# Exponentials in pairs, gelu sessions moved, and expert weights two units later in a fused Mamba and MoE layer

**Profiler page.** How to read it: one execution, slowest core, us unless ns; L and a number is a source line. 1 busy time by engine, 2 the same in 40 slices (tenths; PEclk the granted TensorE clock), 3 DMA queues, 4 the chain that set the end, 5 groups by cost and what they waited for, 6 DMA issues and landing times.

```text
span 6607.6 us, 52615 instructions
## 1 busy us (share of the span) xinstructions
PE 5082.0 (77%) x13698; PEld 1768.6 (27%) x13698; DVE 5207.4 (79%) x5531; ACT 4186.7 (63%) x6801; POOL 3375.6 (51%) x2532
## 2 busy tenths in 40 slices
PE   4677787778777777777777777778778778777788
PEld 1122222222222222222222222222222222222223
DVE  5877788778888777887778787778877788877783
ACT  4666666666566666666665666666666666666664
POOL 3645555555555555555455555555554555554550
PEclk7788888898888888888988889888888888898889
DMA  6866666666666666666666666666666666666661
GB/s 173 234 178 181 180 193 190 185 183 185 181 188 189 182 180 180 192 187 188 179 183 186 187 186 183 179 181 193 187 188 177 179 182 195 182 188 176 185 190 33
DMA packets 365988, 1200.65 MB, mean 182 GB/s; under 512 B 69056, under 2 KB 70112, under 8 KB 365432
## 3 DMA queue, kind: packets, MB, share of 16 engines
q1 hardware_dynamic: 365688, 1197.29, 62.7%
HBM read 1113.13 MB, written 83.89 MB: 181 GB/s over the span
## 4 chain that ended last, share of the span: by engine, by line
PE 43%; ACT 23%; DVE 19%; issue 11%; DMA 3%; SPq 1%; POOL 1%; DVEq 0%; ACTq 0%; POOLq 0%
PE ga L396 28%; DVE pa L807 9%; PE gd L416 8%; ACT L700 4%; ACT L713 4%; DVE hy L776 4%; ACT pa L593 4%; ACT hc L588 3%; PE py L388 3%; DMA dd<-spill 2%; DVE za L824 2%; ACT ge L706 1%; ACT hc L571 1%; PE py L385 1%; PE ga L473 1%
## 5 line engine op out<-in xcount | busy, mean ns | idle before, releaser
L956 POOL TENSOR_TENSOR dd<-dd,bs 128x512 f32<-128x512 f32 x2048 | 2726.4, 1344 | 2032.3 <-DMA dd<-spill 1946.8
L807 DVE TENSOR_TENSOR_SCAN pa<-pa,state,dd 128x512 f32<-128x512 f32 x2048 | 2571.3, 1277 | 641.8 <-ACT pa L593 628.2
L593 ACT ACTIVATE pa<-dd,small_s 128x512 f32<-128x512 f32 x2048 | 1380.0, 685 | 73.4 <-DMA dd<-spill 38.8
L396 PE MATMUL ga<-tn_s,w_s 128*128 128x512 f32 x2048 | 1132.4, 689 | 354.1 <-ACT hc L571 180.3
L776 DVE TENSOR_TENSOR hy<-pa,cs 128x1024 f32<-128x1024 f32 x1024 | 1245.8, 1217 | 116.9 <-PE py L388 101.3
L416 PE MATMUL gd<-hc,w_s 128*128 128x512 f32 x2048 | 1013.2, 629 | 13.4 <-DVE hc L814 13.4
L583 ACT ACTIVATE state<-pa 128x2 f32<-128x2 f32 x1024 | 171.8, 168 | 1173.0 <-DVE hy L776 1171.3
L396 PE MATMUL ga<-xs_s,wx_s 128*128 128x512 f32 x1024 | 574.8, 713 | 233.5 <-ACT gl L636 224.9
L388 PE MATMUL py<-hy,red_s 128*32 128x512 f32 x4096 | 621.7, 683 | 146.9 <-DVE hy L776 146.9
L396 PEld LDWEIGHTS ga<-tn_s,w_s 128*128 128x128 f32 x2048 | 408.3, 215 | 954.8 <-issue 446.1
L416 PEld LDWEIGHTS gd<-hc,w_s 128*128 128x128 f32 x2048 | 389.6, 200 | 639.8 <-issue 599.9
(11 more groups left out here) (131 smaller groups left out, 5886.2 us busy)
## 6 DMA issues: line engine op xcount, KB each, us to landing
dd<-spill SPq DMA_DIRECT2D x2048, 384.0 KB, 4.4
dd<-spill SPq DMA_DIRECT2D x2048, 128.0 KB, 4.8
spill<-v SPq DMA_DIRECT2D x128, 512.0 KB
xn_s<-in_x SPq DMA_DIRECT2D x32, 512.0 KB, 8.0
x_s<-in_x SPq DMA_DIRECT2D x32, 512.0 KB, 6.3
out_y<-fin_s SPq DMA_DIRECT2D x64, 256.0 KB, 6.2
w_s<-in_w SPq DMA_DIRECT2D x2, 2048.0 KB
hy<-in_taps SPq DMA_DIRECT2D x1, 256.0 KB
```

The lines of the kernel that those rows point to most:

```text
L396: ins = mm(bank_[:], w, r, start=(k == 0), stop=(k == len(pieces) - 1))
L593: f(pa[:, u % 4, :], dd[:, u % SLOTS, 0, :], ACT.Exp, scale=col("A", group(u)[2])).then_inc(sem["exp"], 1)
L807: nc.vector.tensor_tensor_scan(pa[:, u % 4, :], pa[:, u % 4, :], dd[:, u % SLOTS, 1, :], state_at(n if i % PER_IMAGE else None), ALU.mult, ...
L956: tt(at, at, bs[:, c % 2, :], ALU.mult).then_inc(sem["bx"], 1)
```

**Timings so far.**

| | before |
|---|---|
| median of 3 runs | 6601.82 us (6595.55 to 6608.95) |
| the profiled execution's own time | 6609.47 us |
| its span in the profile | 6607.6 us |
| PE matmul busy | 5082.0 us (77%) |
| DVE busy | 5207.4 us (79%) |
| ACT busy | 4186.7 us (63%) |
| POOL busy | 3375.6 us (51%) |
| table loads of ACT | 460, 590.2 us |

**Computes.**

```python
def mamba(x, ...):                     # x: 64 channels of a token; DI = 128, NS = 16
    xz = x @ W_in.T
    xc, z = split(xz)
    xc = silu(causal_conv4(xc) + b_conv)
    x_dbl = xc @ W_xproj.T
    dt = softplus(x_dbl[..., :RK] @ W_dt.T + b_dt)
    Bm, Cm = x_dbl[..., RK:RK + NS], x_dbl[..., RK + NS:]
    a = exp(dt[..., None] * A)
    bx = dt[..., None] * Bm[:, :, None, :] * xc[..., None]
    # h = a_t * h + bx_t ;  y_t = sum_n h * C_t
    y = scan(a, bx, Cm) + xc * D_par
    return (y * silu(z)) @ W_outp.T

def conv(x):                           # (4, 256, 64, 64), tokens = 4 * 4096
    xs = layernorm(x) in 4 chunks of 64 channels
    yn = layernorm(mamba(xs))
    ym = gelu(yn @ W_fc1.T + b_fc1) @ W_fc2.T + b_fc2 + skip_scale * xs
    return silu(batchnorm(ym @ W_out.T))

x = x + conv(ln_c(x))
t = tokens(x); n = ln_t(t)
p = softmax(n @ router_w.T); keep the best 2, scaled to sum 1
out = n
for e in range(8):
    out += combine[:, e] * (gelu(n @ w1[e] + b1[e]) @ w2[e] + b2[e])
x = t + out
```

**Change tried.** At each even slot `u` ACT now writes the exponentials of units `u + 2` and `u + 3`, one behind the other; before, each slot `u` had the one of `u + 2`. The sessions of tanh and gelu are put at other slots (11 to 10, 7 to 6 and 7 to 8 for gates; (3, 7) to (3, 8), (3, 11) to (3, 12) for experts), and the one of experts 6 and 7 goes from slot 14 of chunk 3 to slot 2 of chunk 0 of the next round. Weights of the early experts 2 and 3 are written and used two units later on PE and DVE (slots 9 and 10 to 11 and 12), and the work that hangs on them follows.

```diff
--- before.py
+++ after.py
@@ -31,15 +31,17 @@
 PARTS = 3
 RING = 8
 LATE_SLOTS = [1, 2, 3, 4, 5, 6, 8, 9, 10, 11, 12, 13]
-WEIGH_SLOTS = [5, 6, 9, 10]
+WEIGH_SLOTS = [5, 6, 11, 12]
+WEIGH_AT = {4: 0, 5: 1, 9: 2, 11: 3}
+XZ_AT = {0: 7, 1: 6, 2: 7, 3: 7}
 EARLY_SLOTS = [2, 3, 4, 6, 7, 8, 9, 10]
-GATE_AT = {0: 11, 1: 7, 2: 8, 3: 7}
-FORWARD_AT = {0: 11, 2: 12}
-EARLY_GELU = {(2, 8): (0, 1), (3, 7): (2, 3)}
-LATE_GELU = {(3, 11): (4, 5), (3, 14): (6, 7)}
-WEIGHT_SLOTS = [0, 2, 3, 5]
+GATE_AT = {0: 10, 1: 6, 2: 8, 3: 8}
+FORWARD_AT = {0: 10, 2: 12}
+EARLY_GELU = {(2, 8): (0, 1), (3, 8): (2, 3)}
+LATE_GELU = {(3, 12): (4, 5), (0, 2): (6, 7)}
+WEIGHT_SLOTS = [0, 2, 5, 6]
 DOWN_SLOTS = [1, 2, 3, 4, 7, 8, 9, 10]
-DOWN_3 = [12, 12, 12]
+DOWN_3 = [13, 13, 13]
 DOWN_1 = [8, 9, 10, 11, 12]
 DOWN_2 = [0, 1, 1, 2, 4]
 TOPK_STEPS = 22
@@ -121,7 +123,7 @@
     ga_evac=_ga, exp=_exp, saved=_saved, gate=_prep_in,
     gate_o=[(0, 1)], rstd=_pairs, rstd_h=[(0, -1)], rstd_t=[(0, 1)], sp_exp=_prep, sp_ln=_prep,
     yn_aff=_pairs, skip_in=[(0, 0), (1, 0)], tail_sq=[(0, 1)], head_sq=[(0, -1)],
-    edge=[(0, -1)], xs=[(0, -1)], topk_exp=[(0, 1)], late_gelu=[(e, 1) for e in range(4, 8)], early_gelu=[(e, 1) for e in range(4)],
+    edge=[(0, -1)], xs=[(0, -1)], topk_exp=[(0, 1)], late_gelu=[(6, 2), (7, 2), (4, 1), (5, 1)], early_gelu=[(e, 1) for e in range(4)],
 
     gd_evac=_gd, weighted=[(e, 2) for e in range(4, 8)], scan=_unit, hc_mul=_two,
     yg=_shifted, sp_err=_prep, sp_round=_prep, xc=_prep_in, sp_sum=_prep, dt=_prep,
@@ -433,7 +435,7 @@
                     for u in range(UNITS):
                         if on(0, i) and u in (6, 10, 14):
                             reduce(c, u // 4 - 1)
-                        if late and c in (0, 2) and u == 11:
+                        if late and u == {0: 10, 2: 11}.get(c):
                             pe.wait_ge(*after("yn_aff", i, c))
                             for hh in range(2):
                                 for m in range(2):
@@ -455,8 +457,8 @@
                                 for hh in range(2):
                                     ins = mm(gd[hh * DM:(hh + 1) * DM, :], wf2_s[:, k, :], gl[:, hh, k, :], start=(k == 0), stop=(k == 1))
                             ins.then_inc(sem["gd_full"], 1)
-                        if c == 3 and on(1, i) and u + 1 in WEIGH_SLOTS:
-                            e = WEIGH_SLOTS.index(u + 1)
+                        if c == 3 and on(1, i) and u in WEIGH_AT:
+                            e = WEIGH_AT[u]
                             to_dve(2, ("bc", e), [(sele_s[:, e, :], combT[:])])
                         if late and c in (0, 2) and u == 2:
 
@@ -582,9 +584,9 @@
                     to = state[:, start:start + 2]
                     f(to, pa[:, 2 * j % 4:2 * j % 4 + 2, T - 1], ACT.Copy).then_inc(sem["saved"], 1)
 
-                def gelus(c, experts, done):
+                def gelus(c, experts, done, back=0):
                     for e in experts:
-                        act.wait_ge(*after("ga_evac", i, (c, ("h", e, 1))))
+                        act.wait_ge(*after("ga_evac", i, (c, ("h", e, 1)), back=back))
                         f(hc[:, e, :, :], hc[:, e, :, :], ACT.Gelu).then_inc(sem[done], 1)
 
                 def exp(c, u):
@@ -605,18 +607,20 @@
                             act.wait_ge(*after("hc_mul", i, was))
                             save(*was, 0)
                             act.wait_ge(*after("saved", i, was))
-                        if u + 2 < UNITS:
-                            if on(0, i):
-                                exp(c, u + 2)
-                        elif on(0 if c + 1 < CH else -1, i):
-                            exp((c + 1) % CH, u + 2 - UNITS)
+                        if u % 2 == 0:
+                            for n in (u + 2, u + 3):
+                                if n < UNITS:
+                                    if on(0, i):
+                                        exp(c, n)
+                                elif on(0 if c + 1 < CH else -1, i):
+                                    exp((c + 1) % CH, n - UNITS)
                         if late and c in (0, 2) and u == 3:
                             y = full(c, "outp")
                             f(yn[:], y, ACT.Copy)
                             f(sq2[:, 0, :], y, ACT.Square).then_inc(sem["ga_evac"], 1)
                         if late and c in (0, 2) and u == 7:
                             rstd(c, "var", "eps", "rstd")
-                        if u == 7 and on(prep_in(c), i):
+                        if u == XZ_AT[c] and on(prep_in(c), i):
                             x_in = full(c, "X")
                             act.wait_ge(*after("dt", i, c))
                             f(acc, x_in, ACT.Identity, bias=col("b_conv")).then_inc(sem["ga_evac"], 1)
@@ -673,7 +677,7 @@
                             f(sq2[:], xn[:], ACT.Square).then_inc(sem["head_sq"], 1)
                         if c == 1 and on(-1, i) and u == 8:
                             rstd(1, "hvar", "head_add", "rstd_h")
-                        if late and c in (0, 2) and u == 10:
+                        if late and u == {0: 9, 2: 10}.get(c):
                             affine(c)
                         if c == 1 and u == 12 and on(-1, i):
                             act.wait_ge(*after("ga_evac", i, (1, "Z")))
@@ -695,7 +699,7 @@
                         gates, forward = on(prep_in(c), i) and u == GATE_AT[c], late and u == FORWARD_AT.get(c)
                         tail_gate = c == 1 and on(1, i) and u == GATE_AT[c]
                         early = EARLY_GELU.get((c, u), ()) if on(1, i) else ()
-                        after_early = LATE_GELU.get((c, u), ()) if on(1, i) else ()
+                        after_early = LATE_GELU.get((c, u), ()) if on(1 if c else 2, i) else ()
                         if gates or forward or tail_gate or early or after_early:
                             act.preload_act_table_set("gelu_and_others")
                             if tail_gate:
@@ -709,7 +713,7 @@
                                     for m in range(2):
                                         f(gl[:, hh, m, :], full(c, ("F", hh, m)), ACT.Gelu, bias=col("b_fc1", m)).then_inc(sem["ga_evac"], 1)
                             gelus(2, early, "early_gelu")
-                            gelus(3, after_early, "late_gelu")
+                            gelus(3, after_early, "late_gelu", back=0 if c else 1)
                             act.preload_act_table_set("natural_log_exp_and_others")
 
             rounds(act, one)
@@ -808,7 +812,7 @@
                                                          state_at(n if i % PER_IMAGE else None), ALU.mult, ALU.add).then_inc(sem["scan"], 1)
                         if c == 0 and on(2, i) and u in WEIGHT_SLOTS:
                             e = 4 + WEIGHT_SLOTS.index(u)
-                            dve.wait_ge(*after("late_gelu", i, e, back=1))
+                            dve.wait_ge(*after("late_gelu", i, e, back=1 if e < 6 else 0))
                             dve.wait_ge(*after("ga_evac", i, (3, ("bc", e, 0)), back=1))
                             w = late_w[e - 4].unsqueeze(1).to_broadcast([P, 2, T])
                             tt(hc[:, e, :, :], hc[:, e, :, :], w, ALU.mult).then_inc(sem["weighted"], 1)
```

**Forecast.** No engine is full; hand-overs between PE, DVE and ACT take the time. Gross 13 us a round, a third kept: 4.7 us, or 150 us over 32 rounds, 6602 - 150 = 6452; predicted 6450 us, range 6340 to 6580.

**Outcome.** The kernel now needs 2.3% less time.

The changed kernel takes 6448.97 us (median of 4 runs, 6434.55 to 6452.58), the kernel before 6600.52 us in the same comparison. The ratio is 0.9765, with a 95% interval of 0.9747 to 0.9783: 2.35% faster. The forecast was 6450 us.

The account below looks back on a forecast made before the run.

Parts of the forecast that it names:

- what a session costs behind single exponentials: Chunk 2, session starting at 3180.73: DVE's 6.93 us wait shrinks about 2.4 us by one more scan and one hy product.
- the first session: Chunk 2's session with DVE's 6.93 us wait: both exponentials written ahead of it, about 2.4 us less a round.
- the forward session: Same chunk 2, DVE wait 5.84 us: exponentials written ahead give the same 2.4 us less a round.
- the wait between: Chunk 2, DVE's 2.23 us wait between the two sessions: half of it, perhaps 1 us less a round.
- the weights two units later: Chunk 3, 9.70 us wait for third expert weight: two more units and a session one slot later hide about 5 us.
- the session that left slot 14 of chunk 3: Session leaves the place where it costs DVE 2.44 us: 2.4 us less a round.
- The discount: A third of gross 13 us kept, 4.7 us a round: two exponentials ahead of evacuations hold a PE bank 0.7 us longer.
- its strongest way to the other side: PE and banks bind, sessions at slots 10 and 6 wait, waits reappear: 2 us more a round, 6665 us; slower 0.10.

**Why the time came out 1 us from the forecast though half of its terms were wrong.**

**The main cause.** A session is a stretch of ACT between two table loads; DVE lacks exponentials behind it. The gain of 2.35% comes from exponentials in pairs and moved sessions together, and neither has it alone: the kernel before took 6601 us, with pairs alone 6610 us (ratio 1.0012), with the moves alone 6575 us (0.9967), with both 6449 us (0.9765). Timed from chunk to chunk by an instruction that DVE has once in each (means over 26 rounds, as all means below), pairs alone gain 2.5 us a round in chunk 2 (55.26 to 52.73) and lose 3.0 in chunk 1 (49.28 to 52.24); what they gain in chunk 3 (0.8) they lose in chunk 0 (0.7), where the wait behind the last session only moves from unit 1 to unit 2. The moves alone gain 3.1 in chunk 3 (53.67 to 50.55) and lose 2.0 in chunk 1. Both together gain 2.5 in chunk 2 and 5.3 in chunks 3 and 0, where the two alone add up to 3.2. Added to the moves, pairs shorten DVE's waits in these two chunks from 15.2 to 13.2 us: at the session at slot 8 of chunk 3 DVE waits 5.82 us for the odd unit without them and 1.16 for an exponential with them, though part of that time comes back as waits for PE and for a gelu. And chunk 1 loses 2.8 us once, where the two alone add up to 4.9: with the moves alone DVE waits 5.5 us there behind the session at slot 6 for the odd unit's exponential, and with pairs 0.8. The total is a gain of 5.0 us a round, against a loss of 0.3 for pairs alone and a gain of 1.1 for the moves alone.

**Right: what a session costs behind single exponentials.** In chunk 2 the forecast said that DVE, with the odd unit's exponential written ahead of the session, does one more scan and one product, and waits 2.4 us less than 6.93. In the round read it waits 4.69, 2.24 less (4.71 with pairs alone); as a mean the wait fell from 6.83 to 4.96, 1.9 less. With the sessions at their new even slots but single exponentials, DVE waits 823.1 us in all for exponentials; with pairs 345.8.

**Mis-sized: chunk 2.** The forecast summed 5.8 us for it (2.4 for the first session, 2.4 for the forward session, 1 for the wait between). The chunk became 2.5 us shorter. The forward session is the one that holds the gelus of the MLP; its wait fell by 1.5 as a mean (5.54 to 4.06), and the one between, 1.6, went away whole. So 4.9 us of waits for exponentials went, and two things took half of it. DVE came sooner to its products and waited 1.0 us more for PE (0.78 us behind the first session in the round read, where none stood before). And its small instructions of the routing, 128x32 values each, took 2.6 us instead of 1.2, because more of them now fall beside an operation of POOL: of 64 casts in the whole execution 46 took over 0.4 us, each ending within 0.15 us of the end of one of POOL's operations; before, it was 15.

**Wrong: the weights two units later.** The forecast took about 5 us a round off the wait of 9.70 us for the third expert weight, because two scans and a product, and a session one slot later, could now hide it. This place became 2.3 us shorter as a mean (10.56 to 8.31), and not by the two units: with the weights back at their old slots and all else changed, the kernel took 6447.8 us against 6449.0, so the two units are worth nothing. DVE then waits 7.74 us for the gelu of the same session and 0.47 for an exponential, 8.21 in all; with the later weights it waits 2.16, 1.76, 1.16 and 3.13, again 8.21. What shortened this place (10.79 to 8.21 us in like rounds) seems to be the place of the session itself. Before, PE filled both of its banks in the first 2.5 us of the session (a late expert's weight, then `B`), and ACT emptied them only behind it, so PE stood for 4.54 us and wrote the expert weight after that; the timeline of PE in the kernel before, and then in the changed kernel with the weights at their old slots, shows both:

```profile
1011.96 1.12 PE L396 MATMUL ga<-xcs,wb_s 128*128 128x512 f32 x2
1017.62 1.78 PE L396 MATMUL ga<-xcs,wc_s 128*128 128x512 f32 x2 [4.54 <-ACT gl L573]
1019.33 0.60 PE L403 MATMUL gd<-combT,sele_s 24*128 24x512 bf16 x1
```

```profile
994.34 1.12 PE L398 MATMUL ga<-xcs,wb_s 128*128 128x512 f32 x2
995.30 1.02 PE L398 MATMUL ga<-xcs,wc_s 128*128 128x512 f32 x2
996.25 0.39 PE L405 MATMUL gd<-combT,sele_s 24*128 24x512 bf16 x1
```

In the first, ACT's session ran from 1010.60 to 1016.14; in the second from 996.11 to 1001.65, one slot later, behind the emptying of both banks (at 994.44 and 995.50), and PE writes `C` as it begins and the weight in its first 0.53 us. This is read from the timelines; no run moved that session alone.

**Mis-sized: the session that left slot 14 of chunk 3.** The forecast took its whole wait, 2.44 us a round. Put back there in the changed kernel (6481 us), it costs 2.06 us of wait and 32 us of time, 1.0 a round.

**The discount: its stated reason was found, its size was not.** The forecast kept about a third of 13 us, because the exponentials ahead of everything hold PE's banks longer (0.7 us each; measured 0.61). It took off 8.5 us (13.2 to 4.7); chunk 1, where this was found, lost 2.8 us, and the rest of what was taken off stands for terms that were too high. In chunk 1, where ACT, PE and DVE hand over one after another (projection, X, gates, mean, variance), the emptying of a bank that PE waits for starts one exponential later: 2.26 us from the save of the state to PE's first matmul for X, against 1.65. With chunk 1 alone put back to its old order (single exponentials, session and evacuations at slot 7), it takes 49.1 us and not 52.1, and the kernel 6373 us (ratio 0.9654). So chunk 1 gave back 1.1%, and most likely the pairs did it, which had little to gain there: with them alone, and the session where it was, the chunk takes 52.2 us. A second piece lies in chunk 0, and it is what the forecast named as its strongest way to the other side (sessions moved earlier, waits for PE behind them): the forward matmuls, one slot earlier, stand ahead of PE's last down piece and wait for ACT's session, so DVE waits 4.92 us for PE before `fin_s` where it waited 0.48. With the last four down pieces moved one slot ahead, that wait fell from 186.7 to 34.5 us in total, but the one for exponentials rose by 118.5 and the kernel took 6421 us, 28 us less (the intervals overlap).

**What agrees only by sum.** The forecast's terms before the discount (5.8 in chunk 2, 2.4 and 5 around chunk 3) came out as 2.5 in chunk 2 and 5.3 in chunks 3 and 0 together, less 2.8 in chunk 1: 5.0 us a round in mid-kernel, and 152 us over the 32 rounds, 4.7 each, where 4.7 were forecast. The forecast also took a round for 206 us; it is 202.2, and nothing hung on it. That the time came within about 1 us of 6450 was luck: terms too high met a discount guessed at a third.

**Left open.** Why the moves alone lose 2.0 us in chunk 1 was not separated: the gate session at slot 6 puts the exponential of unit 9 behind it (a wait of 5.52 us there in one round), but no run had that move alone. Nor was it measured alone what the session of chunk 3 is worth at slot 8 instead of 7, or how the 3.0 us that chunk 1 gets back divide between single exponentials and the session's slot; pairs alone, with the session at slot 7, cost as much (52.24 us), which points to the pairs.

**What to carry to other kernels.**

A wait named in the trace is worth what its successor leaves: before counting a wait as gain, look what else the same engine would lack at that moment (here exponential, weight and gelu all hung on one session). Work written ahead of everything pays where a long blocking session follows, and can cost its length at a hand-over where another engine waits for a bank to be emptied (0.61 us at the one read here); choose by stage, not for the whole kernel. Read from the timelines, but not measured alone: put a blocking session behind the emptying of all banks that another engine needs for its next work.

**What the runs showed of the hardware.**

A change of ACT's table set costs the load and nothing beside it here. A pair of exponentials of the changed kernel ended at 1048.86 us (1047.55 + 1.31):

```profile
1047.55 1.31 ACT L595 ACTIVATE pa<-dd,small_s 128x512 f32<-128x512 f32 x2
1048.87 1.28 ACT L704 ACT_TABLE_LOAD   x1
1050.16 1.06 ACT L710 ACTIVATE ge<-za 128x1024 f32<-128x1024 f32 x1
```

The load begins 0.01 us behind them and the tanh 0.01 us behind the load. The Trainium skill, in "ScalarE: Activation LUTs", section "What ACT_TABLE_LOAD costs", gives 1283 ns for the load and about 1380 ns of drain with it. The trace agrees on the first figure (1283 ns mean over 460 loads) and shows no drain as idle time of the engine: the 460 loads together have 8.1 us of idle before them. For this kernel the measurement decides.

A DVE operation with two inputs in SBUF took twice its time beside POOL. The two instructions of line 879 of the changed kernel took 2.80 us, while two of POOL's products, one of which takes 1.27 us alone, took 3.59 together:

```profile
1095.03 2.80 DVE L879 TENSOR_TENSOR xn_s<-xn_s,rs 128x512 f32<-128x512 f32 x2 [0.55 <-ACT rs L558]
...
1092.13 1.27 POOL L960 TENSOR_TENSOR dd<-dd,bs 128x512 f32<-128x512 f32 x1 [6.20 <-DMA dd<-spill]
1093.69 3.59 POOL L960 TENSOR_TENSOR dd<-dd,bs 128x512 f32<-128x512 f32 x2 [0.29 <-DMA dd<-spill]
```

The shortest instruction of line 879 took 0.68 us, these two 1.40 each. The Trainium skill says in "SBUF — State Buffer", section "Who interferes with whom", that such a DVE instruction contends with a GpSimd instruction that reads SBUF; by that rule, the trace agrees.

A small cast of DVE can wait for a whole operation of POOL. The same 128x32 cast took 0.18 us in the kernel before, with POOL idle (first fence), and 1.14 in the changed kernel, where it ended 0.04 us behind POOL's products (second):

```profile
1171.61 0.18 DVE L930 CAST c<-comb 128x32 bf16<-128x32 f32 x1
```

```profile
1154.75 1.14 DVE L934 CAST c<-comb 128x32 bf16<-128x32 f32 x1
...
1152.14 3.71 POOL L960 TENSOR_TENSOR dd<-dd,bs 128x512 f32<-128x512 f32 x3
```

Two such casts stand in each round. All 64 together took 21.8 us before and 47.2 after.
